# Layer A's maxima computed a group sooner, with layer F's first steps reordered, V's copies shared by two engines and one product moved

## The diff under test

The group 1 maxima of layer A's next batch are computed beside F's score units 13 to 23 together with group 0 (24 units over 11 steps instead of 12 over 12). Before A's score units stands group 2, and beside A's score units 2 to 22 only group 3, in 12 of 21 steps. In the batches after the first, group 0's negation and transposition move into F, at score units 21 and 23. In F, ScalarE makes the first parts of the next queries (`next_queries`, `q_part1`) among group 1's denominators instead of behind them, copies the maxima row ahead of a denominators unit instead of behind it, and issues the copies of the choices (`repeat_hots`) at units 4 (two), 17 and 23. V's four copies are split between VectorE (tiles 0 and 2) and ScalarE (tiles 1 and 3). In the turn one product moves ahead of the projection.

```diff
@@ -99,8 +99,21 @@
-FIRST_AT = 12
-FIRST = {FIRST_AT + n: (n,) for n in range(STAGES * HG["A"])}
+FIRST_AT = 13
+A_UNITS = STAGES * HG["A"]
+FIRST = {FIRST_AT + n: range(24 * n // 11, 24 * (n + 1) // 11) for n in range(11)}
+
+
+
+LATE = {2 + 11 * n // 6: n for n in range(A_UNITS)}
+
+
+NEGATE_A, TRANSPOSE_A = 21, 23
+
+
+def pre_groups(a):
+
+    return (0, 1, 2) if a == 0 else (2,)
@@ -108,7 +121,7 @@
-PREP = {"q1": 0, "q2": 0, "K": 1, "k0": 1, "k_rest": 2, "k1": 3, "k2": 4}
+PREP = {"q2": 0, "K": 1, "k0": 1, "k_rest": 2, "k1": 3, "k2": 4}
 LAST_AT = {36 + n: T * E - TURN + n for n in range(TURN)}
@@ -116,7 +129,7 @@
 NEXT_AT = 7
-HOTS_AT = {("F", 2): 0, ("F", 5): 1, ("F", 8): 2, ("F", 11): 3}
+HOTS_AT = {4: (0, 1), 17: (2,), 23: (3,)}
 @dataclass(frozen=True)
@@ -261,7 +274,7 @@
         q1, q_r, q2, q3 = sem("q1"), sem("q_r"), sem("q2"), sem("q3")
         k_ready, kf, k1, k_r, k2, k3 = (sem(n) for n in ("k_ready", "kf", "k1", "k_r", "k2", "k3"))
         parts_out = {n: sem(f"parts_out_{n}", 16 * PARTS) for n in "qk"}
-        v_ready, va = sem("v_ready", T), sem("va", T)
+        v_ready, va, vb = sem("v_ready", T), sem("va", T // 2), sem("vb", T // 2)
         resid = sem("resid", 2)
         gelu_done, w_ready, x1_done = sem("gelu_done", 1 + T), sem("w_ready"), sem("x1_done")
         gate_ready, gate_exp, gate_step, gt_ready, gmt_done = (
@@ -468,7 +481,7 @@
                     if exp_done["F"].count(a - 1, UNITS["F"]):
                         pe.wait_ge(exp_done["F"].sem, exp_done["F"].count(a - 1, UNITS["F"]))
                 for t in range(T):
-                    dst = free("A", "V", t, (va, a, t + 1))
+                    dst = free("A", "V", t, ((va, vb)[t % 2], a, t // 2 + 1))
                     r = slice(t * P, t * P + P)
                     mm3(dst[:], xh[:, r], xl[:, r], wv_h[:], wv_l[:]).then_inc(v_ready.sem, 1)
@@ -578,7 +591,8 @@
                 elif u >= 2:
                     pe.wait_ge(exp_done[k].sem, exp_done[k].count(b, u - 3 if k == "A" and u >= WIDE + 4 else u - 1))
                 elif k == "A":
-                    pe.wait_ge(va.sem, va.count(b, T))
+                    pe.wait_ge(va.sem, va.count(b, T // 2))
+                    pe.wait_ge(vb.sem, vb.count(b, T // 2))
                 else:
                     pe.wait_ge(chosen.sem, chosen.count(b, choices(T * E - 1 + u)))
                 dst = score_bank(k, u)
@@ -640,28 +654,25 @@
                 n_units = STAGES * HG["A"]
-                for g in range(2):
-                    if g == 0 and a > 0:
-                        continue
+                for g in pre_groups(a):
                     pe.wait_ge(restacked_a[g].sem, restacked_a[g].count(a, 16 * RESTACK["A"]))
                     for n in range(n_units):
                         max_unit("A", a, g, n)
                         if a > 0:
                             outputs(a - 1, "pre", n)
-                        if g == 1 and n == n_units // 2 - 1:
+                        if a == 0 and g == 1 and n == n_units // 2 - 1:
                             maxima_transposed("A", a, 0)
                 for g in range(GROUPS):
-                    if g + 2 < GROUPS:
-                        pe.wait_ge(restacked_a[g + 2].sem, restacked_a[g + 2].count(a, 16 * RESTACK["A"]))
-
                     pe.wait_ge(mrow["A"][g % 2].sem, mrow["A"][g % 2].count(a, 16 * MROWS["A"] * (g // 2 + 1)))
                     for s in range(STAGES):
                         n = g * STAGES + s
                         for j in range(HG["A"]):
                             u = n * HG["A"] + j
                             score_unit("A", a, g, s, j)
-                            if g + 2 < GROUPS:
-                                max_unit("A", a, g + 2, s * HG["A"] + j)
+                            if u in LATE:
+                                if LATE[u] == 0:
+                                    pe.wait_ge(restacked_a[3].sem, restacked_a[3].count(a, 16 * RESTACK["A"]))
+                                max_unit("A", a, 3, LATE[u])
                             if a > 0 and ("A", u) in OUTPUTS:
                                 outputs(a - 1, "A", u)
                             elif a > 0 and u == min(LAST_AT):
@@ -694,10 +705,13 @@
                             if f + 1 < B and u == PREP["K"]:
                                 keys_a(f + 1)
                             if f + 1 < B:
-                                if u == FIRST_AT:
-                                    pe.wait_ge(restacked_a[0].sem, restacked_a[0].count(f + 1, 16 * RESTACK["A"]))
-                                for m in FIRST.get(u, ()):
-                                    max_unit("A", f + 1, 0, m)
+                                for first in FIRST.get(u, ()):
+                                    g_a, m = divmod(first, A_UNITS)
+                                    if m == 0:
+                                        pe.wait_ge(restacked_a[g_a].sem, restacked_a[g_a].count(f + 1, 16 * RESTACK["A"]))
+                                    max_unit("A", f + 1, g_a, m)
+                                if u == TRANSPOSE_A:
+                                    maxima_transposed("A", f + 1, 0)
                             if s == 1 and j == 0 and g + 1 < GROUPS:
                                 maxima_transposed("F", f, g + 1)
                         if n == 1:
@@ -726,12 +740,14 @@
             def turn(a):
                 f, first = a - 1, T * E - TURN
+                if f >= 0:
+                    product(f, first + 1)
                 project_back(a, (0, 1, 2))
                 if f >= 0:
-                    product(f, first + 1)
+                    product(f, first + 2)
                 project_back(a, (3,))
                 if f >= 0:
-                    for u in range(first + 2, T * E - 2):
+                    for u in range(first + 3, T * E - 2):
                         product(f, u)
                 transposed("F", a)
                 if f >= 0:
@@ -853,34 +869,49 @@
                 nc.scalar.activation(lnd[:, g % 2, 0:c], den[:, g % 2, 0:c], ACT.Ln).then_inc(ln_done[k].sem, 1)
             def prepare(a, u):
-                if u == PREP["q1"]:
-                    q_part1(a)
-                elif u == PREP["k0"]:
+                if u == PREP["k0"]:
                     k_part0(a)
                 elif u == PREP["k1"]:
                     k_part1(a)
+            def firsts(a, u):
+                for first in FIRST.get(u, ()):
+                    g, m = divmod(first, A_UNITS)
+                    denominators("A", a, g, m)
+                    if m == A_UNITS - 1:
+                        logs("A", a, g)
+
+            def values_a(a):
+
+                for t in range(1, T, 2):
+                    act.wait_ge(v_ready.sem, v_ready.count(a, t + 1))
+                    copy(val[:, t], ps_m[BANK[("A", "V", t)]][:]).then_inc(vb.sem, 1)
+
+            def next_queries(b):
+
+                for sent in pair_sent:
+                    act.wait_ge(sent.sem, sent.count(b, 2 * 16 * SENDS))
+                act.wait_ge(rows_copied.sem, rows_copied.count(b, 4 * COPIES))
+                if b + 1 < B:
+                    q_part0(b + 1)
+
             def attention(k, b):
                 n_units = STAGES * HG[k]
-                outs = b if k == "F" else b - 1
-                for g in range(2):
-                    if k == "F" or g == 1 or b == 0:
-                        for n in range(n_units):
-                            denominators(k, b, g, n)
-                            if g == 1 and n == (1 if k == "F" else n_units // 2 - 1):
-                                maxima(k, b, 0)
-                        logs(k, b, g)
-                if k == "F":
-                    for sent in pair_sent:
-                        act.wait_ge(sent.sem, sent.count(b, 2 * 16 * SENDS))
-                    act.wait_ge(rows_copied.sem, rows_copied.count(b, 4 * COPIES))
-                    if b + 1 < B:
-                        q_part0(b + 1)
+                if k == "A":
+                    values_a(b)
+                for g in (0, 1) if k == "F" else pre_groups(b):
+                    for n in range(n_units):
+                        denominators(k, b, g, n)
+                        if g == 1 and n == (1 if k == "F" else n_units // 2 - 1):
+                            maxima(k, b, 0)
+                        if k == "F" and g == 1 and n == 3:
+                            next_queries(b)
+                        if k == "F" and g == 1 and n == 4 and b + 1 < B:
+                            q_part1(b + 1)
+                    logs(k, b, g)
                 for g in range(GROUPS):
                     for s in range(STAGES):
                         n = g * STAGES + s
-                        if outs >= 0 and (k, n) in HOTS_AT:
-                            repeat_hots(outs, HOTS_AT[k, n])
                         if n >= 2:
                             act.wait_ge(pv_done[k].sem, pv_done[k].count(b, n - 1))
                         elif k == "A":
```

(42 more changed lines are left out.)

## The computation

```python
# layer A, x = layernorm(input)
Q = split_heads(x, 16); K = split_heads(x @ Wk + bk, 16); V = split_heads(x @ Wv + bv, 16)
attn = softmax(einsum('bhqd,bhkd->bhqk', Q, K) + causal_mask)
o = merge_heads(einsum('bhqk,bhkd->bhqd', attn, V))
y = input + x + gelu(o) @ Wf + bf
# layer F, x = layernorm(y)
q, k = heads(x @ w_q, 8), heads(x @ w_k, 8)
gates = sigmoid(heads(x @ w_gate)); gm = one_hot(argmax(gates)) * gates
values = einsum('bhne,ehdk,bnd->bhnk', gm, value_experts, x)
attn = softmax(causal(einsum('bhid,bhjd->bhij', q * 64**-0.5, k)))
out = einsum('bhij,bhjk->bhik', attn, values)
return y + einsum('bhne,ehkd,bhnk->bhnd', gm, output_experts, out).sum(heads)
```

## Where the time went without the edit

| | |
|---|---|
| median of 3 runs | 1348.77 us |
| the profiled execution, time / span | 1347.51 / 1345.8 us |
| mean granted clock of TensorE | 0.951 |
| TensorE busy | 1160.4 us (86%) |
| ScalarE busy | 967.8 us (72%) |
| VectorE busy | 872.1 us (65%) |
| GpSimd busy | 306.1 us (23%) |
| share of the chain that ended last | PE 38%, ACT 27%, DVE 15%, issue 12%, DMA 5% |

### Profiler output for the unedited kernel

The page is one execution under the profiler, slowest core; times in us unless marked ns, Lnnn a source line. Parts: engine busy times, 40 slices in busy tenths (PEclk is TensorE's granted clock), DMA queues, the critical chain, the costliest instruction groups (busy, mean ns, idle before and its releaser), DMA issues.

```text
span 1345.8 us, 19795 instructions
## 1 busy us (share of the span) xinstructions
PE 1160.4 (86%) x5720; PEld 634.3 (47%) x5720; DVE 872.1 (65%) x2725; ACT 967.8 (72%) x2671; POOL 306.1 (23%) x418
## 2 busy tenths in 40 slices
PE   2797898898888989899888989889898898989998
PEld 1126643366424754247433564336642475434653
DVE  4625757577574866758576585756758486764845
ACT  3894777948597686966779577795779767696660
POOL 1023311232102411133112231123220241112220
PEclk8567999999999999999999999999999999989999
DMA  6211240022300323003320124102240032300310
GB/s 184 65 66 33 51 123 20 4 64 67 109 2 4 80 79 81 2 11 72 105 55 2 45 50 112 37 4 64 59 114 4 4 80 77 83 2 3 72 48 24
DMA packets 43644, 72.71 MB, mean 54 GB/s; under 512 B 9664, under 2 KB 25408, under 8 KB 43216
## 3 DMA queue, kind: packets, MB, share of 16 engines
q1 hardware_dynamic: 38416, 54.67, 15.0%
q10 hardware_dynamic: 5120, 16.78, 4.8%
HBM read 45.34 MB, written 8.80 MB: 40 GB/s over the span
## 4 chain that ended last, share of the span: by engine, by line
PE 38%; ACT 27%; DVE 15%; issue 12%; DMA 5%; POOL 2%; SPq 2%; ACTq 0%; DVEq 0%; POOLq 0%
ACT masked L838 13%; ACT pt L895 9%; PE ps_m L624 7%; PE ps_o L615 6%; DVE masked L1153 4%; PE ps_exp L441 3%; PE ps_max L721 2%; DVE pt L1304 2%; PE ps_exp L531 2%; PE ps_m L441 2%; PE ps_exp L443 2%; DMA s2q<-mt_f 2%; PE ps_exp L442 2%; PE ps_m L443 2%; PE ps_m L442 2%
## 5 line engine op out<-in xcount | busy, mean ns | idle before, releaser
L1153 DVE CUSTOM_DVE_ANT_0 masked<-ps_max,mask 128x512 f32<-128x512 f32 (+3 forms) x768 | 353.5, 487 | 207.9 <-PE ps_max L529 100.0
L838 ACT ACTIVATE masked<-masked,low 128x512 f32<-128x512 f32 (+3 forms) x768 | 426.1, 558 | 65.5 <-DVE low L1153 62.2
L895 ACT ACTIVATE pt<-ps_exp 128x384 f32<-128x384 f32 (+1 forms) x480 | 247.7, 523 | 95.7 <-PE ps_exp L532 75.6
L1036 POOL TENSOR_SCALAR_AFFINE_SELECT pt<-pt 128x512 f32<-128x512 f32 (+2 forms) x192 | 133.3, 695 | 697.3 <-ACT pt L895 697.3
L624 PE MATMUL ps_m<-at,oe_sb 128*128 128x512 f32 x416 | 220.7, 620 | 5.6 <-DVE at L1204 3.5
L615 PE MATMUL ps_o<-pt,val 128*32 128x128 f32 (+6 forms) x1536 | 191.9, 476 | 12.1 <-POOL pt L1036 11.6
L529 PE MATMUL ps_max<-s2k,s1q 72*128 72x512 bf16 (+3 forms) x512 | 141.8, 326 | 34.4 <-DMA s2k<-onesb_d 21.9
L1204 DVE TENSOR_TENSOR at<-osb,hots 128x512 f32<-128x512 f32 x208 | 145.3, 705 | 15.5 <-PE ps_m L624 15.5
L838 ACT ACTIVATION_READ_ACCUMULATOR masked<-masked,low 128x1 f32 x768 | 149.7, 195 | 0.0
L529 PE MATMUL ps_exp<-s1q,s2k 75*128 75x384 bf16 (+3 forms) x384 | 104.9, 324 | 44.0 <-ACT pt L895 41.5
L531 PE MATMUL ps_exp<-s1q,s1k 128*128 128x256 f32 (+2 forms) x256 | 100.1, 402 | 19.9 <-DMA s2q<-mt_f 19.7
(11 more groups left out here) (170 smaller groups left out, 1919.0 us busy)
## 6 DMA issues: line engine op xcount, KB each, us to landing
hots<-hot_d ACTq DMA_DIRECT2D x64, 256.0 KB, 4.1
s1q<-parts_q SPq DMA_DIRECT2D x96, 96.0 KB
s2k<-parts_k SPq DMA_DIRECT2D x96, 96.0 KB
s1q<-pt SPq DMA_DIRECT2D x64, 128.0 KB, 2.3
s1k<-pt SPq DMA_DIRECT2D x64, 128.0 KB, 2.3
parts_q<-pt SPq DMA_DIRECT2D x24, 128.0 KB, 2.3
parts_k<-pt SPq DMA_DIRECT2D x24, 128.0 KB, 3.0
x_sb<-in_x SPq DMA_DIRECT2D x8, 256.0 KB, 2.8
```

What stands on the lines that cost most here:

```text
L838: last = nc.scalar.activation(e, e, ACT.Exp, bias=low[:, g % 2, c:c + 1], scale=-1.0, accum_out=den[:, g % 2, c:c + 1])
L895: nc.scalar.activation(pt[:, (n % 2) * 4 + j, 0:c1 - c0], score_bank(k, u)[:, c0:c1], ACT.Exp).then_inc(exp_done[k].sem, 1)
L1036: nc.gpsimd.affine_select(out=v, in_=v, compare_op=ALU.is_ge, fill=0.0, base=0, pattern=[[0, HG[k]], [0, m], [1, P]], channel_multiplier=- ...
L1153: last = v.tensor_tensor_reduce(out=masked[:, u % JUNK, c0:c0 + w], in0=src[:, c0:c0 + w], in1=mask[:, S - w:S], scale=-1.0, scalar=POS, o ...
```

## Timing with the edit

The kernel now needs 2.7% less time.

| | before | after |
|---|---|---|
| median, us | 1350.08 (1348.03 to 1361.11, 4 runs) | 1315.60 (1313.98 to 1318.13, 4 runs) |
| ratio | | 0.973, 95% interval 0.9674 to 0.9786 |
| span of the profiled execution, us | 1345.8 | 1312.8 |
| mean granted clock of TensorE | 0.951 | 0.966 |

The kernel is 34 us faster. These are parts 1 and 4 of the page of the kernel after: busy time and share of the span, and the chain's shares by engine.

What follows compares the result with a forecast made beforehand. ScalarE was taken to bound A's first half (31.9 of 33.5 us busy). Terms -8.5 + 5.5 - 1.1 - 1.2 = -5.3 us per batch, seven times -37, gave 1312 us, 8 in 10 within 1288 to 1342.

Steps and rivals of the forecast that it cites:

- The balance of a batch: Sum of all terms over one batch: 5.3 us shorter, seven times, giving 37 us less and 1312 us.
- A's first half: Layer A's scores, 699.5 to 733 in the batch shown: twelve fewer maxima units save 8.5 us per batch.
- The price of a unit: One denominator unit on ScalarE in layer A: (31.9 - 13.1)/24 = 0.78 us, so twelve free 9.4 us.
- F's second half: Scores of F, 664 to 685, receiving the twelve units: 5.5 us longer, the last units falling behind the V stage.
- The opposite case: F's second half: each moved unit stalls TensorE's queue, 15 us instead of 5.5, 1378 us in all; chance of slower 0.08.
- V's copies and the earlier negation: V's four copies on two engines instead of one, first maxima negated before the turn to A: 1.1 us saved.
- F's first half: Choices' second copy out of a maxima row's way (4.27 us to land) and query parts started sooner: 1.2 us saved.
- The product in the turn: The product moved up in the turn to A: worth nothing.

## Looking back

### Why the prediction's time was right and its account of the causes was not

The forecast was 1312 us with a range of 1288 to 1342; 1315.6 was measured. The balance of a batch, -5.3 us, was met with -5.0 (160.0 to 155.0), but that is luck: of its terms only the one put at nothing was met within 1 us. Layer A's first half and V with the negation came out worse than forecast, by 3.0 and 1.3 us, and F's first and second half better, by 2.1 and 1.3 us.

**The main cause.** Most of the gain is the reordering at F's start, not the move of the maxima. With everything but the move the kernel gained 31 of the 34 us (1351.0 to 1320.0); with the move alone it gained 14 (1351.0 to 1337.1). In the other order it is the same: on top of the move, and with V's four copies left on VectorE, the reordering took the kernel from 1337.1 to 1309.6 us, 28 us. The largest single part found is the making of the next queries two denominator units sooner: alone it gained 14 us (1351.6 to 1337.5). It takes away the 1.9 to 2.2 us in each batch in which TensorE's queue stood at the product of the next keys, ahead of F's own scores. In five of seven batches before, the granted clock fell in that half (0.92 or 0.93), and with the queries made sooner in one of seven. Issuing the copies of the choices at other steps and copying the maxima rows earlier gained 8 us alone.

**A's first half, forecast -8.5 us, measured -5.5.** That ScalarE bounds it was right: 28.03 of 28.09 us busy in a batch at a granted clock of 1.00, and with twelve units' denominators nearly left out and nothing else touched the half fell from 28.1 to 25.7. Three sizes were off. The forecast cut the stage at 699.5 to 733, 33.5 us, while TensorE's half ran from 700.0 to 729.9, so a tail of ScalarE's queue that runs into the second half was counted as if it had to be saved here; only 0.7 us came back there. The price of a unit was too high: 0.78 us were forecast, from two stretches said to have as many exponentials, which have 26 and 22. ScalarE's busy time fell by 6.7 us in A's first half and by 1.1 in its second, 7.8/12 = 0.65 us a unit. And it took nearly all of ScalarE's 9.4 us as saved. With the denominators nearly left out, 5.4 us less work on ScalarE brought 2.4 us, as scores and exponentials then wait for each other through two banks. With the units moved away whole and the clock at 1.00 on both sides, the half fell from 28.1 to 23.4 us; the rest of the 5.5 us is that three of the six halves averaged before ran at 0.94 and took 29.8 us, and after the change none did.

**F's second half, forecast +5.5 us, measured +4.2** (23.2 to 27.5). ScalarE's busy time rose by 7.2 us, less than the 9.4 counted, because a unit costs less and because three of the units fall behind the half, as the forecast said, beside the V stage. The opposite case, in which each moved unit stalls TensorE's queue and this half grows by 15 us, did not come: 4.7 us was the most, with the move alone (23.24 to 27.97).

**V's copies and the earlier negation, forecast -1.1 us, measured +0.2.** Here a step failed in sign. The forecast gave ScalarE's idle 3 of 4.5 us in the V stage to the last denominators and counted the two copies of V on the same engine as a gain. ScalarE works in order, so the copies came behind the denominators: TensorE waited 1.14 us for the bank and the stage grew from 3.25 to 4.64 us. With all four copies on VectorE again the changed kernel took 1309.6 us instead of 1315.6. The Trainium skill, PSUM — Partial Sum Buffer, section Engine vs sequencer instructions, calls the queues of ScalarE, VectorE and GpSimd strict FIFO; the trace agrees, as the first copy of V, ready at 675.19, starts at 676.73, right behind the row of maxima at 676.58. The stage behind V fell from 11.0 to 9.8 us. With V's copies all on VectorE it was 10.0, with the move alone as with the reordering too, so the move with the earlier negation brings 1.0 of this and the split about 0.3.

**F's first half, forecast -1.2 us, measured -3.3.** The cause was named in passing and its size missed; this is the step that failed most, as it hid the main cause. The forecast read the 4.27 us that a maxima row's DMA took (the wait of score unit 12 for it fell from 1.52 to 0.23 us in the batch read), and had no price for the wait of 2.20 us at the keys' product, which the timeline of the kernel before shows, with the releaser beside it. The queries made sooner took 1.9 us off this half alone, and the copies of the choices with the maxima rows 1.0.

**The product in the turn, forecast 0.** The turn is 10.9 us before and after. The experts' stage, which the sum left out, grew by 0.2.

**What stays open.** The parts alone give 14 (queries) and 8 us (choices and rows), and all but the move gives 31. Some 5 of the missing 9 us are the shorter stage ahead of A's scores (0.7 us in seven batches), where V's copies were split and the last units were not in the way (with each part alone that stage took 11.6 and 11.3 us, not less than the 11.0 before); the rest was not taken apart, nor the choices from the rows. The move on top of all else is worth 4 us with V's copies split (1320.0 to 1315.6 us), from runs whose intervals overlap. What it is worth on top with the four copies on VectorE isn't shown, as no kernel has everything but the move and the split.

### What to carry to other kernels

An instruction for the next iteration that stands in a busy engine's queue ahead of the current iteration's work can stop it; look in the timeline for the single longest wait of the engine with the most to do (here 2.20 us, TensorE's longest in the batch read), before moving load about. A move of load from one full stage to another is worth only the difference: here -5.5 and +4.2 us, with the first and the last batch paying 7.6 and gaining 7.8. And an idle gap of an engine can be given away only once: two things that were both to fill the 3 us of ScalarE beside V made the V stage 1.4 us longer in each batch.

### What the runs showed of the hardware

A lower granted clock of TensorE went with a longer stage even where TensorE is not the busiest engine. A's first half took 28.1 us at a granted clock of 1.00 and 29.8 at 0.94 with the same 28.0 to 28.2 us of ScalarE. F's second half with the move, where TensorE is the busiest, took 26.8 us at 1.00 and 29.1 at 0.88. In the kernel before, the matmul of 512 columns took 0.63 us instead of 0.40 some 3 us after TensorE's idle 2.2 us, with a granted clock of 0.56 from 646 to 649 us. The Trainium skill, TensorE: Matmul & The Clock Gate, Part 1, gives the clock two levels, 1.2 GHz when the engine has been idle and 2.4 GHz when busy; the two durations fit that, with part of each being no column time. So a wait of 2 us may cost more than itself: such a wait stood in all seven batches, and the clock fell behind it in five. That the wait made it fall was not shown by a run that changed the wait alone.

ScalarE's fixed part per activation is what makes a denominator unit dear: 128 columns took 0.39 us and 512 took 0.71, which leaves 0.28 us that don't depend on the columns, and an activation of 16 columns took 0.30.
